# Residual add moved from VectorE to GpSimd and started tile by tile inside the last expert, with four buffers instead of two

### What does this kernel compute?

```python
def reference(...):
    x = L0_attn_x                       # (8, 2048, 1024) f32
    xn = _layernorm(x, axis=-1)
    x = x + _L0_attn_ref(xn, ...) + _L0_ffn_ref(xn, L0_ffn_Wr, L0_ffn_We)
    return x
...
    # _L0_ffn_ref, D = 1024, E = 8, top 2
    logits = jnp.einsum('btd,ed->bte', x, Wr)
    top_vals, top_idx = jax.lax.top_k(logits, K)
    w = jax.nn.softmax(top_vals, axis=-1)
...
    expert_out = jnp.einsum('becd,edf->becf', expert_in, We)
...
    out = jnp.einsum('btk,btkd->btd', w, gathered)
```

### What was edited?

The residual adds are issued on GpSimd. Each waits for its own token tile's last eviction by the eighth expert, not for the end of all experts. Two more buffers, `reps` and `bpool2`, both unused by then, make a rotation of four; the loads wait for the end of the gate stage, where those two were last used. Loads and stores stay on their queues, and `dma` is untouched.

```diff
+                repsf = reps[:].rearrange("p a b -> p (a b)").bitcast(F32)
+                bp2f = bpool2[:].rearrange("p a b -> p (a b)").bitcast(F32)
+                pbs = (fpool[:, :], bp1f, repsf, bp2f)
                 out_toks = {}
                 add_toks = {}
                 w("sync", "dv", t_lgt_hl)
                 w("sync", "pe", t_lrawT_pe)
                 w("sync", "pe", t_st2_pe)
+                w("sync", "dv", t_zg)
                 for tc in range(NT):
-                    pb = fpool[:, :] if tc % 2 == 0 else bp1f
-                    if tc >= 2:
-                        w("sync", "dv", add_toks[tc - 2])
+                    pb = pbs[tc % 4]
+                    if tc >= 4:
+                        w("sync", "gp", add_toks[tc - 4])
                     tx = dma("d1", pb[:, 0:1024], x_tm[128 * tc:128 * (tc + 1), :])
-                    w("vector", "d1", tx)
-                    if tc == 0:
-                        w("vector", "dv", t_moe)
-                    if tc >= 2:
-                        w("vector", "d3", out_toks[tc - 2])
-                    add_toks[tc] = dve("tensor_tensor", pb[:, 1024:2048],
+                    w("gpsimd", "d1", tx)
+                    w("gpsimd", "dv", moe_ev[7 * NT * 2 + tc * 2 + 1])
+                    if tc >= 4:
+                        w("gpsimd", "d3", out_toks[tc - 4])
+                    add_toks[tc] = gps("tensor_tensor", pb[:, 1024:2048],
                                        accA[:, tc, :], pb[:, 0:1024], ALU.add)
-                    w("scalar", "dv", add_toks[tc])
+                    w("scalar", "gp", add_toks[tc])
                     out_toks[tc] = dma("d3", y[128 * tc:128 * (tc + 1), :],
                                        pb[:, 1024:2048])
                 w("scalar", "d3", out_toks[NT - 1])
```

### What does the profiler show before the change?

How to read it: one execution, slowest core, us unless ns; L and a number is a source line. 1 busy time by engine, 2 the same in 40 slices (tenths; PEclk the granted TensorE clock), 3 DMA queues, 4 the chain that set the end, 5 groups by cost and what they waited for, 6 DMA issues and landing times.

```text
span 1207.5 us, 11136 instructions; the slowest of 8 cores (1197.9 to 1207.5 us)
## 1 busy us (share of the span) xinstructions
PE 882.6 (73%) x3914; PEld 357.9 (30%) x3914; DVE 469.2 (39%) x708; ACT 103.6 (9%) x123; POOL 23.6 (2%) x42
## 2 busy tenths in 40 slices
PE   0233180899997997605559999999999999999700
PEld 0000020333345332100013344444444444444300
DVE  0124776101331006276863344444444444444422
ACT  0122000221001220512210000000000000000000
POOL 2000000000000000000000000000000000000000
PEclk9976585899996996755559999999999999999955
DMA  2567400003003004000000040412304030300176
GB/s 46 119 195 139 70 0 1 1 1 64 6 11 60 1 1 70 21 14 1 0 0 1 1 71 1 70 27 43 62 9 70 1 70 1 70 1 1 35 243 244
DMA packets 23301, 55.60 MB, mean 46 GB/s; under 512 B 4752, under 2 KB 4752, under 8 KB 22224
## 3 DMA queue, kind: packets, MB, share of 16 engines
q0 software_dynamic: 16160, 29.68, 14.6%
q1 hardware_dynamic: 4208, 12.63, 3.5%
q10 hardware_dynamic: 2880, 12.58, 2.7%
HBM read 76.18 MB, written 8.39 MB: 70 GB/s over the span
## 4 chain that ended last, share of the span: by engine, by line
PE 64%; DVE 16%; DMA 12%; issue 4%; ACT 2%; DVEq 1%; POOL 0%; ACTq 0%; POOLq 0%
PE PS L168 64%; DMA ar<-x_fm 5%; DVE scr_b L178 5%; DVE ar L178 4%; DVE srow L178 3%; DMA y<-fpool 3%; DMA y<-bpool 2%; DVE reps L178 1%; ACT bpool L185 1%; DMA wg_sb<-wg_t 1%; ACT qrow L185 1%; DVEq L177 1%; DVE qrow L178 0%; DVE bpool L178 0%; DVE drow L178 0%
## 5 line engine op out<-in xcount | busy, mean ns | idle before, releaser
L168 PE MATMUL PS<-ar 128*128 128x512 bf16 (+1 forms) x3200 | 704.4, 378 | 17.1 <-DVE ar L178 9.5
L168 PEld LDWEIGHTS PS<-ar 128*128 128x128 bf16 x3200 | 302.7, 99 | 382.9 <-issue 53.4
L178 DVE SCALAR_TENSOR_TENSOR ar<-PS,lc,ar 128x512 bf16<-128x512 f32 x256 | 192.2, 751 | 251.0 <-PE PS L168 251.0
L178 DVE CAST ar<-PS 128x512 bf16<-128x512 f32 x96 | 66.4, 692 | 167.9 <-PE PS L168 164.7
L168 PE MATMUL PS<-ar,ones_c_b 128*1 128x512 bf16 x64 | 24.1, 517 | 88.0 <-ACT bpool L185 87.8
L185 ACT ACTIVATE ar<-PS 128x512 bf16<-128x512 f32 x64 | 38.2, 597 | 94.5 <-PE PS L168 94.5
L168 PE MATMUL PS<-bpool,wg_sb 64*128 64x512 bf16 x32 | 18.7, 584 | 28.0 <-DVE ar L178 28.0
L185 ACT ACTIVATE bpool<-ar 128x2048 bf16<-128x2048 bf16 x16 | 30.6, 1910 | 85.3 <-DMA ar<-x_fm 47.3
L168 PE MATMUL PS<-bias_b,ones_b 1*128 1x512 bf16 x96 | 37.1, 387 | 0.0
L168 PEld LDWEIGHTS PS<-ar,ones_c_b 128*1 128x1 bf16 x64 | 5.4, 95 | 104.7 <-issue 102.8
L168 PE MATMUL PS<-drow,ones_b 1*128 1x512 bf16 x8 | 4.6, 581 | 40.1 <-DVE crow L178 33.6
(11 more groups left out here) (112 smaller groups left out, 275.0 us busy)
## 6 DMA issues: line engine op xcount, KB each, us to landing
ar<-we POOLq DMA_DIRECT2D x8, 2048.0 KB, 15.0
fpool<-x_fm SPq DMA_DIRECT2D x4, 1024.0 KB, 8.4
ar<-x_fm POOLq DMA_DIRECT2D x8, 512.0 KB, 6.8
bpool<-x_fm ACTq DMA_DIRECT2D x4, 1024.0 KB, 5.5
fpool<-x_tm SPq DMA_DIRECT2D x8, 512.0 KB, 4.2
bpool<-x_tm SPq DMA_DIRECT2D x8, 512.0 KB, 4.0
y<-fpool ACTq DMA_DIRECT2D x8, 512.0 KB, 4.1
y<-bpool ACTq DMA_DIRECT2D x8, 512.0 KB, 4.1
```

The source lines that it names most:

```text
L168: i = eng.matmul(out, l, r, start=start, stop=stop)
L178: getattr(eng, name)(*a, **k).then_inc(S["dv"], 1)
```

### How long did it take before?

| | before |
|---|---|
| time, median of 3 runs | 1209.02 us (1208.46 to 1209.65) |
| the profiled execution's own time | 1209.08 us |
| its span, slowest core (core 5) | 1207.5 us |
| spans of the 8 cores | 1197.9 to 1207.5 us |
| PE busy | 882.6 us (73%) |
| DVE busy | 469.2 us (39%) |
| ACT busy | 103.6 us (9%) |
| POOL busy | 23.6 us (2%) |
| granted PE clock from 1040 to 1140 us | 1.00 of full speed |
| PE busy from 1140 us on | 0.00 us |

### What was expected?

The prediction took the serial chain of stores as the bound: started 50 us earlier at unchanged pace, it ends at 1159 us, and 2 us off for the last four stores gives 1157 us, range 1148 to 1171 us.

### What happened to the run time?

The edit saved 4.3% of the run time.

| | before | after |
|---|---|---|
| time, median | 1208.52 us (10 runs) | 1155.91 us (9 runs) |
| ratio after / before | | 0.9565, 95% interval [0.9556, 0.9575] |
| profiled execution's own time | 1209.08 us | 1156.14 us |
| its span, slowest core | 1207.5 us (core 5) | 1154.3 us (core 0) |
| first store, slowest core | 1140.75 us | 1089.33 us |

The kernel became 4.35% faster, 52.6 us.

What follows compares the result with a forecast made beforehand.

Steps and rivals of the forecast that it cites:

- the chain would move as a whole: End of the kernel: first store at about 1090.6 us, 50 us earlier; stores keep their pace, so the end moves to 1159 us.
- reading of this pace: Store chain before the change: first store at 1140.75 us, fourteen more at 4.1 to 4.3 us, 66.8 us to the end.
- The stores that run alone: Last four stores, without loads beside them: 2.6 us instead of 4.1 us, some of 6 us back, 2 us taken.
- The price of the GpSimd add: Each residual add on GpSimd: estimated 2.9 us, under the 3.43 us between tiles, so it costs only once.
- The strongest way to a slower kernel: Sixteen serial GpSimd adds set the end above 7.3 us each; at 8 us, 1220 us of time; slower kernel's chance 0.03.
- The floor: Earliest end of the kernel: last eviction at 1139.2 us plus an add and a store, 1145 us.

### Why was the prediction right?

**The main cause.** The end of the kernel is a chain of sixteen stores, each waiting for the one before to land, and the change starts that chain inside the last expert instead of after it. The first store moved from 1140.75 to 1089.33 us, by 51.4 us, and the span shrank by 53.2 us. With only the early start taken away, GpSimd and the four buffers kept, the kernel took 1206.2 us, ratio 0.9984 [0.9974, 0.9993], against 0.9565 [0.9556, 0.9575] for the whole change.

**That the chain would move as a whole.** The prediction kept the pace of the stores and moved their start by 50 us. From the first store to the end it was 66.8 us before and 65.0 us after. While loads run beside it, a store starts 4.4 us after the last one in both kernels (the first twelve stores, median of the 8 cores), although TensorE and VectorE now work beside it. They pay nothing either: evictions of 751 ns in both, granted clock 1.00 in the last expert. The prediction's reading of this pace was off and did no harm: it had one store and fourteen more at 4.1 to 4.3 us, and there are sixteen, the first two near 5.8 us and the last two 2.7 us; it used only their sum, the 66.8 us. As for the port that the two engines share, the Trainium skill, SBUF — State Buffer, section "Who interferes with whom", says that a VectorE instruction with at most one SBUF input, outside its two-port modes, does not contend with GpSimd. The evictions, which read one tensor from PSUM and one from SBUF beside the weight of each token, agree with that: 751 ns with the adds beside them and without.

**The stores that run alone.** The prediction counted 4.1 us down to 2.6 us for each of the last four stores, which have no loads beside them, 6 us in all, and took 2 us of that without working it out. They ran 2.70 us apart, and the whole chain was 1.8 us shorter. What it overlooked is that the last two stores already ran alone before, 2.72 us apart, so that only two more could gain; that 2 us came out is partly luck. This is where the extra buffers act: with two buffers and the early start only the last two stores ran alone, and the kernel took 1159.0 us, ratio 0.9598 [0.9583, 0.9612], 4 us more than with four buffers by the ratios and 3 us by the medians. That the lone stores account for all of it is read from the traces and was not measured by itself.

**The price of the GpSimd add.** The estimate was 2.9 us, three streams at the 0.95 us of a fill with one; it took 2.14 us. These 0.8 us, and a first tile that was complete at 1086.9 us on the slowest core instead of 1087.6 us, put the first store at 1089.3 instead of 1090.6 us. The miss is small, as one add is all that the chain pays. The Trainium skill, GPSIMD Engine Reference, section "Elementwise — side-by-side cycle accounting", gives about 2.6 cycles an element for the two-input add and a measured 4497 ns for 2048 float32 elements. The 2136 ns here, for 1024 elements of which one input is bf16, are 5% under half of that; the ratio to VectorE's 1225 ns is 1.74, below the page's 1.96.

**The strongest way to a slower kernel** was a slow GpSimd add. The prediction said that the sixteen adds set the end only above 7.3 us each. That misreads its own sum: with tile 0 complete at 1087.6 us and a last store of 3 us, 1087.6 + 16 x 7.3 + 3 = 1207.4 us is where the kernel would be no faster than before, while the adds set the end as soon as one takes longer than the stores' pace of about 4.4 us. The mechanism is real, only the add of 2.14 us is far from it. With each add done twice the adds did become the chain, one tile every 4.55 us, and the kernel took 1165.0 us. The prediction's sum for it, 1087.6 + 16 x 4.55 + 3 = 1163.4 us of span, compares with 1163.8 us measured.

**The floor.** The prediction put it at 1145 us, the last eviction plus an add and a store, which is a span; the time of a run lies 1.5 to 1.9 us above its longest span. With each store no longer waiting for the store before it to land, and each load no longer for the load before it, the kernel took 1147.0 us, with a span of 1144.0 us in the profiled run; with the stores alone freed it took 1151.2 us, the loads having become the chain. So about 9 us of the kernel after are still this serial waiting: 4.7 us went with the stores' waits and 4.2 us more with the loads'. What freeing the loads alone gives was not measured.

**Not the engine.** The move to GpSimd itself brought nothing here. With the adds early on VectorE the kernel took 1155.0 us, ratio 0.9562 [0.9547, 0.9576]. VectorE had 1.72 us for each eviction of 0.75 us, and an add of 1.23 us for every second eviction fits in between.

### What carries over to other kernels?

When a kernel ends in a serial chain, ask for the earliest moment at which its first link has its data, and take the gain as the distance between that moment and the present start; the links' own pace carries over if the engines it now runs beside have room. Read from the rows whether the engine matters at all: here a 2.14 us and a 1.23 us add gave the same time, since both were under the 4.4 us from one store to the next. Before calling what remains a bandwidth limit, look whether each transfer waits for the last to land. After freeing one direction look at the chain again: here freeing the stores gave 4.7 us, left the loads as the chain, and freeing those too gave another 4.2 us.

### What did the runs show of the hardware that was not expected?

Stores of 512 KB that wait for each other follow at 2.70 us when no load runs beside them, and at about 4.4 us when loads do. With stores and loads freed from waiting for the ones before them, a store took longer to land, a median of 5.5 us against 4.2 us on the slowest core, and yet its DMA engines moved 307 GB/s against 239 GB/s in the same 20 us (291 to 312 against 225 to 263 GB/s over the cores): more transfers in flight made each slower and the whole faster. TensorE's granted clock was 1.00 in these 20 us on every core of both.
